# The RMS norm's sums of squares taken on ScalarE from a second, token-major copy of x

## The chip, the cores and the metric

The kernel runs on the eight cores of one Trainium2 chip, the same program on each, with no traffic between them. The time is the device time in microseconds (us) of the slowest core. A core has TensorE (PE: matmuls; PEld: its weight loads), VectorE (DVE), ScalarE (ACT), GpSimd (POOL) and SyncE (SP), which only issues DMAs here. The engines run side by side, each through its own list in order, and meet at semaphores.

## What is computed

x is float32, [4, 128 channels, 128 rows, 512 columns]. One layer, cut to what matters:

```python
ms = mean(square(x), axis=1)                      # over the 128 channels, one number a token
y = x * rsqrt(ms + 1e-6) * g_norm
a, b = split(einsum('oc,bcft->boft', w_in, y) + b_in)   # 512 -> 2 x 256 channels
y = a * sigmoid(b)
y = silu(depthwise_conv3x3(y) + b_dw)             # 256 channels, causal in the columns
out = x + einsum('co,boft->bcft', w_out, y) + b_out
```

## The kernel before, in words

Each core has one image half: 64 rows (plus one from the other half for the convolution). Channels lie on the 128 partitions. Work goes by **fronts** m, two rows or 1024 tokens each: 33 fronts (the first holds one row only), and 32 output pairs. In the main loop, step s (2 to 35) runs front s through the projection, pair s-2 through the convolution and pair s-3 through the output projection. "Front s+1" and the like below are of that step.

Of a front the engines do this:

- **Norm.** The tile xr holds x. ACT squares it into xsq (`square`, L361). PE multiplies the squares with a matrix of ones into p_norm, the right half of the bank p_blk (`sum_squares`, L655, four 128x256 matmuls). DVE scales to the mean and adds the epsilon (`mean_squares`, L535). A small DMA turns the row of means so that each partition holds eight tokens (`gather_ms`, L194), POOL takes the power -0.5 (`inverse_rms`, L302), a DMA writes the result to DRAM (`send_rinv`, L204), and another spreads it to all partitions as rinv_b (`spread_rinv`, L214). POOL multiplies x by it into xn (`normalise`, L310).
- **Projection.** xn is split into a high part (ACT, `xn_high`, L370) and a low part (POOL, `xn_low`, L317). PE multiplies in three passes into p_b and p_a (L642), for each of two channel halves. ACT makes the sigmoid from tanh (L382) and a scale-and-add (L390, `half_up`), and DVE gates (`gate0` L547, `gate1` L562).
- **Convolution.** The first 128 channels go over PE: DMAs move the gated rows y0 into a blocked layout yb (`move_y`, L228, four DMAs), ACT takes the high part (`block_high`, L402), POOL the low part (`block_low`, yb_lo, L325), and PE runs four groups of twelve matmuls (`conv(m, g)`, L699) that share one bank, p_blk. ACT applies silu to each group (`silu_block`, L414). A pair needs yb_lo of its own front and of the next. The other 128 channels go over DVE as taps (L580), with one tap on ACT (`first_tap`, L425).
- **Output.** PE projects (L714, L716), DVE adds the residual (L593), SP stores.

Each engine's order is written out by hand. A step of PE is: project_b(s,0), conv(s-2,0), project_a(s,0), conv(s-2,1), project_out, project_b(s,1), conv(s-2,2), project_a(s,1), conv(s-2,3), project_out, sum_squares(s+3). A step of ACT squares front s+3 between xn_high(s+1) and the second tanh. A step of POOL is normalise(s+1), inverse_rms(s+2), xn_low(s+1), block_low(s). conv waits for the semaphore of yb_lo; projections wait for that of xn_lo.

Of the kernel before, what the change touches and what calls it, by code (L numbers as in the profile page):

```python
# [5 lines left out]
EPS = 1e-6  # L6
KH, KW = 3, 3
HB = 2
ROWS = 2
PH = 2  # L10
Q = 32
G = 128 // Q
# [6 lines left out]
def conv_block(nc, x, g_norm, w_in_t, b_in, w_dw, w_blk, b_dw, b_blk, w_out_t, b_out, out):  # L19
# [7 lines left out]
    NQ = 32  # L27
    CHUNK = PT // (128 // NQ)
# [58 lines left out]
    with ctx:  # L87
# [9 lines left out]
        ones = sb("ones", [128, NQ])  # L97
# [19 lines left out]
        xsq = sb("xsq", [128, 2, PT])  # L117
        ms_row = sb("ms_row", [128, 2, CHUNK])
        ms_sb = sb("ms_sb", [128, 2, TPP])
        rinv = sb("rinv", [128, 2, TPP])  # L120
# [24 lines left out]
        p_norm = p_blk[:, TB:TB + CHUNK]  # L145
# [8 lines left out]
        sq_ready, ms_ready, ms_read = sem("sq_ready"), sem("ms_ready"), sem("ms_read")  # L154
        rinv_ready = sem("rinv_ready")
        ms_moved = [sem(f"ms_moved{i}") for i in range(2)]
# [18 lines left out]
        def _(sp):  # L175
# [70 lines left out]

            load(0)
            load(1)
# [4 lines left out]
            load(2)  # L253
            gather_ms(0)
            gather_ms(1)
            load(3)
            send_rinv(0)
            spread_rinv(0)
            send_rinv(1)
            gather_ms(2)  # L260
            spread_rinv(1)
            load(4)
            gather_ms(3)
            send_rinv(2)
            spread_rinv(2)
            send_rinv(3)
            move_y(0)
# [16 lines left out]
        def _(pool):  # L284
# [11 lines left out]
            def inverse_rms(m):  # L296
                if not valid(m, FRONTS):
                    return
                pool.wait_ge(ms_moved[m % 2], 16 * (m // 2 + 1))
                if m >= 2:  # L300
                    pool.wait_ge(rinv_out[m % 2], 16 * (m // 2))
                nc.gpsimd.tensor_tensor(rinv[:, m % 2, :], ms_sb[:, m % 2, :], neg_half[:, :], ALU.pow  # L302
# [43 lines left out]
            block_low(2)  # L346
            for s in range(3, STEPS):
                normalise(s + 1)
                inverse_rms(s + 2)
                xn_low(s + 1)  # L350
                block_low(s)

        @blk.scalar
        def _(act):
            def square(m):
                if not valid(m, FRONTS):
                    return
# [103 lines left out]
            block_high(1)  # L461
            for s in range(2, STEPS):
# [6 lines left out]
                square(s + 3)  # L469
# [8 lines left out]
        def _(dve):  # L478
# [7 lines left out]
            nc.vector.memset(ones[:, :], 1.0)  # L486
            nc.vector.memset(xsq[:, 0, 0:T], 1.0)
# [40 lines left out]

            def mean_squares(m):
                if not valid(m, FRONTS):  # L530
                    return
                dve.wait_ge(ms_ready, m + 1)
                if m >= 2:
                    dve.wait_ge(ms_moved[m % 2], 16 * (m // 2))
                nc.vector.tensor_scalar(ms_row[:, m % 2, :], p_norm, 1.0 / C, EPS, ALU.mult, ALU.add  # L535
                                        ).then_inc(ms_read, 1)
# [101 lines left out]
        def _(pe):  # L638
# [44 lines left out]
            def conv(m, g):  # L683
# [10 lines left out]
                if g == 0:  # L694
                    pe.wait_ge(ms_read, min(m + FAST + 1, FRONTS))
# [24 lines left out]
            for m in range(FAST):  # L720
                sum_squares(m)
# [5 lines left out]
            sum_squares(4)  # L727
# [53 lines left out]
```

## Time and profile before

| | |
|---|---|
| median of 3 runs (range) | 557.02 us (556.16 to 557.33) |
| the profiled execution: its own time | 556.51 us |
| its span, slowest core (all: 552.2 to 554.7) | 554.7 us |
| PE busy | 515.1 us, 93% |
| DVE busy | 486.6 us, 88% |
| ACT busy | 372.3 us, 67% |
| POOL busy | 277.6 us, 50% |
| mean granted TensorE clock, slowest core | 0.984 |
| DMA | 86.18 MB, queue's packets 64.3% of 16 engines' span |

The profiled execution's time is its span and 1.8 us around it, and it lies 0.5 us under the median. A row of a time view gives the start, the duration, the engine, the line and what was written from what; in square brackets stands how long the engine had been idle and who released it. Busy shares say little of one stage, so rows of one step in the middle of the span are read, and the chain of work that ended last.

### The profile page before, as it was taken

The numbers are of one execution on the slowest core, as the hardware profiler recorded it, in microseconds if no ns is written. First come the engines' busy times: TensorE is split into PE (matmuls) and PEld (weight loads), VectorE is DVE, ScalarE is ACT, GpSimd is POOL, SyncE is SP. The second block draws the span as 40 slices with busy tenths as digits, with TensorE's granted clock in tenths as the row PEclk, the third lists the DMA queues.
The fourth block names the chain that finished last, engine by engine and source line by source line (L and its number), as shares of the span: only waits on it lengthen the run. The fifth ranks groups of instructions, "written<-read, shape, count | busy, mean of one in ns | idle before, by whom it ended". The sixth has DMA issues, their size and how long they took to land.

```text
span 554.7 us, 8338 instructions; the slowest of 8 cores (552.2 to 554.7 us)
## 1 busy us (share of the span) xinstructions
PE 515.1 (93%) x2836; PEld 387.4 (70%) x2836; DVE 486.6 (88%) x520; ACT 372.3 (67%) x435; POOL 277.6 (50%) x140
## 2 busy tenths in 40 slices
PE   2464999999999999999999999999999999999995
PEld 0243777787778777777777777877777777877771
DVE  2675999999999999999999999999999999999994
ACT  3454777776776677776777677776777677766651
POOL 3344565446645555456546554556556554455110
PEclk9986999999999999999999999999999999999998
DMA  6363667677666767677676666776667778765433
GB/s 161 101 158 69 121 146 172 172 191 165 173 168 176 161 150 165 178 188 162 174 165 180 157 152 165 183 190 157 174 166 169 163 154 165 148 132 138 106 84 113
DMA packets 62573, 86.18 MB, mean 155 GB/s; under 512 B 15940, under 2 KB 49348, under 8 KB 62532
## 3 DMA queue, kind: packets, MB, share of 16 engines
q1 hardware_dynamic: 62532, 85.65, 64.3%
q8 instruction: 23, 0.38, 0.3%
q14 instruction: 18, 0.15, 0.1%
HBM read 34.50 MB, written 16.91 MB: 93 GB/s over the span
## 4 chain that ended last, share of the span: by engine, by line
PE 85%; DVE 5%; DMA 4%; POOL 2%; issue 2%; ACT 1%; SPq 0%; DVEq 0%; ACTq 0%; POOLq 0%
PE p_blk L699 31%; PE p_b L642 16%; PE p_a L642 15%; PE p_o L714 10%; PE p_o L716 9%; PE p_blk L655 3%; DVE p_tap L580 2%; DVE zb L510 1%; POOL rinv L302 1%; DMA rinv_b<-rinv_dram 1%; DMA ms_sb<-ms_row 1%; DMA rinv_dram<-rinv 1%; DMA yb<-y 1%; DMA xr<-x 1%; DVE y L547 0%
## 5 line engine op out<-in xcount | busy, mean ns | idle before, releaser
L580 DVE SCALAR_TENSOR_TENSOR p_tap<-y,wdw,p_tap 128x1024 f32<-128x1024 f32 (+1 forms) x240 | 290.2, 1215 | 7.3 <-ACT p_tap L425 2.0
L699 PE MATMUL p_blk<-yb_hi,block_lo 128*128 128x256 f32 x500 | 141.7, 283 | 8.6 <-POOL yb_lo L325 8.6
L699 PE MATMUL p_blk<-yb_hi,block_hi 128*128 128x256 f32 x500 | 141.8, 284 | 0.0
L699 PE MATMUL p_blk<-yb_lo,block_hi 128*128 128x256 f32 x500 | 141.5, 283 | 0.0
L325 POOL TENSOR_TENSOR yb_lo<-yb,yb_hi 128x1024 fp32r<-128x1024 f32 x33 | 72.0, 2183 | 121.5 <-ACT yb_hi L402 121.5
L382 ACT ACTIVATE sig<-p_b,bin_half 128x1024 f32<-128x1024 f32 (+1 forms) x66 | 72.8, 1104 | 63.0 <-PE p_b L642 63.0
L317 POOL TENSOR_TENSOR xn_lo<-xn,xn_hi 128x1024 fp32r<-128x1024 f32 x30 | 72.1, 2404 | 83.0 <-ACT xn_hi L370 83.0
L699 PEld LDWEIGHTS p_blk<-yb_hi,block_lo 128*128 128x128 f32 x500 | 95.3, 191 | 15.5 <-issue 8.5
L699 PEld LDWEIGHTS p_blk<-yb_hi,block_hi 128*128 128x128 f32 x500 | 95.0, 190 | 5.3
L699 PEld LDWEIGHTS p_blk<-yb_lo,block_hi 128*128 128x128 f32 x500 | 95.4, 191 | 0.0
L414 ACT ACTIVATE zb<-p_blk,bblk 128x256 f32<-128x256 f32 x125 | 59.3, 475 | 41.8 <-PE p_blk L699 40.3
L302 POOL TENSOR_TENSOR rinv<-ms_sb,neg_half 128x8 f32<-128x8 f32 x33 | 54.5, 1653 | 46.2 <-DMA ms_sb<-ms_row 46.2
L642 PE MATMUL p_b<-xn_hi,win_lo 128*128 128x512 f32 x130 | 67.9, 522 | 9.3 <-DVE xn_lo L526 5.8
L390 ACT ACTIVATE sig<-sig,half 128x1024 f32<-128x1024 f32 (+1 forms) x66 | 74.5, 1129 | 0.1
L310 POOL TENSOR_TENSOR xn<-xr,rinv_b 128x1024 f32<-128x1024 f32 x30 | 72.2, 2405 | 0.0
L593 DVE SCALAR_TENSOR_TENSOR xr<-p_o,bout_sb,xr 128x512 f32<-128x512 f32 x62 | 46.6, 751 | 27.7 <-PE p_o L716 27.7
L714 PE MATMUL p_o<-s,wout 128*128 128x512 f32 x124 | 66.6, 619 | 3.7 <-ACT s L436 3.7
L716 PE MATMUL p_o<-z,wout 128*128 128x512 f32 x124 | 63.7, 595 | 0.0
L425 ACT ACTIVATE p_tap<-y,wdw 128x1024 f32<-128x1024 f32 (+1 forms) x40 | 37.3, 944 | 33.3 <-DVE z L580 33.3
L642 PE MATMUL p_a<-xn_hi,win_lo 128*128 128x512 f32 x130 | 52.5, 404 | 0.9 <-DVE y L547 0.9
L642 PE MATMUL p_a<-xn_lo,win_hi 128*128 128x512 f32 x130 | 52.1, 401 | 0.0
L642 PE MATMUL p_a<-xn_hi,win_hi 128*128 128x512 f32 x130 | 52.0, 400 | 0.0
(66 smaller groups left out, 669.8 us busy)
## 6 DMA issues: line engine op xcount, KB each, us to landing
yb<-y SPq DMA_DIRECT2D x132, 128.0 KB, 3.6
xr<-x SPq DMA_DIRECT2D x32, 512.0 KB, 4.9
rinv_b<-rinv_dram SPq DMA_DIRECT2D x32, 512.0 KB, 4.9
z<-zb SPq DMA_DIRECT2D x128, 128.0 KB, 2.7
out<-xr SPq DMA_DIRECT2D x28, 512.0 KB, 3.5
out<-xr SPq DMA_DIRECT2D x8, 256.0 KB, 2.4
ms_sb<-ms_row SPq DMA_DIRECT2D x33, 4.0 KB
rinv_dram<-rinv SPq DMA_DIRECT2D x33, 4.0 KB, 2.6
```

The lines of the kernel that those rows point to most:

```text
L302: nc.gpsimd.tensor_tensor(rinv[:, m % 2, :], ms_sb[:, m % 2, :], neg_half[:, :], ALU.pow).then_inc(rinv_ready, 1)
L310: nc.gpsimd.tensor_tensor(xn[:, :], front(m), rinv_b[:, m % 2, :], ALU.mult).then_inc(xn_ready, 1)
L317: nc.gpsimd.tensor_tensor(xn_lo[:, m % 2, :], xn[:, :], xn_hi[:, m % 2, :].bitcast(fp32), ALU.subtract).then_inc(xn_lo_ready, 1)
L325: nc.gpsimd.tensor_tensor(yb_lo[:, s, :, 1:1 + TB], yb[:, :, :], yb_hi[:, s, :, 1:1 + TB].bitcast(fp32), ALU.subtract).then_inc(yb_lo_read ...
L382: nc.scalar.activation(sig[:, h, first:, :], p_b[:, first:, :], ACT.Tanh, bias=bin_half[:, HB + h:HB + h + 1], scale=0.5).then_inc(tanh_re ...
L390: nc.scalar.activation(s, s, ACT.Identity, bias=half[:, 0:1], scale=0.5).then_inc(sig_ready, 1)
L414: nc.scalar.activation(zb[:, m % 2, g, :], conv_bank(n), ACT.Silu, bias=bblk[:, g:g + 1]).then_inc(zb_ready, 1)
L580: last = nc.vector.scalar_tensor_tensor(out=after[:, r:r + n, :], in0=y1[:, at:at + n, kw:kw + T], scalar=wdw[:, kh * KW + kw:kh * KW + kw ...
L642: ins = nc.tensor.matmul(psum, w, v, start=i == 0, stop=i == len(todo) - 1)
L699: last = nc.tensor.matmul(conv_bank(n), w[:, g, dp, dj, :], v[:, (m + dp) % BLOCK_SLOTS, g, dj:dj + TB], start=i == 0, stop=i == len(todo) ...
L714: nc.tensor.matmul(bank, wout[:, 1, :], s1[:, m % 2, r, :, :], start=True, stop=False)
L716: nc.tensor.matmul(bank, wout[:, 0, :], z0[:, m % 2, PH * r:PH * (r + 1), :], start=False, stop=True).then_inc(p_o_ready, 1)
```

## The change

The host hands over x a second time, as x_tok: front by front, with 128 groups of eight tokens on the partitions and the 128 channels of each token in a row (of the first front the missing row is zeros). SP loads it into a new tile xt (`load_tokens`, 512 KB a front, double-buffered). ACT squares each of the eight tokens of all partitions with one ACTIVATE of 128x128 that also writes its sum over the row to one column of ms_sb. So the mean squares are where POOL wants them, with no matmul, no copy out of PSUM and no gathering DMA. POOL does the scaling itself (ms_eps) ahead of the power. The square of front s+3 stands in the same place of ACT's step; inverse_rms is now that of front s+3, not s+2, in the same place of POOL's step, and so are send_rinv and spread_rinv, which SP now issues behind move_y. Loads of xr run one front less ahead. PE's step has no sum_squares, DVE's no mean_squares.

```diff
-            def gather_ms(m):
-                sp.wait_ge(ms_read, m + 1)
-                if m >= 2:
-                    sp.wait_ge(rinv_ready, m - 1)
-                sp.dma_start(ms_sb[:, m % 2, :],
-                             ms_row[0:128:NQ, m % 2, :].rearrange("a (b j) -> a b j", j=TPP)
-                             ).then_inc(ms_moved[m % 2], 16)
+            def load_tokens(m):
+                if m >= 2:
+                    sp.wait_ge(ms_ready, m - 1)
+                sp.dma_start(xt[:, m % 2, :, :], x_tok[m, :, :, :]).then_inc(xt_loaded[m % 2], 16)
...
             for s in range(1, STEPS):
-                if s + 2 >= FAST:
-                    gather_ms(s + 2)
                 store(s - 4)
-                load(s + 4)
-                if s + 2 >= FAST:
-                    send_rinv(s + 2)
+                load(s + 3)
+                load_tokens(s + 4)
                 move_y(s)
-                if s + 2 >= FAST:
-                    spread_rinv(s + 2)
+                send_rinv(s + 3)
+                spread_rinv(s + 3)
                 move_z(s - 2)
...
             def inverse_rms(m):
-                pool.wait_ge(ms_moved[m % 2], 16 * (m // 2 + 1))
+                pool.wait_ge(ms_ready, m + 1)
+                nc.gpsimd.tensor_scalar(ms_eps[:, m % 2, :], ms_sb[:, m % 2, :], 1.0 / C, EPS, ALU.mult, ALU.add
+                                        ).then_inc(ms_scaled, 1)
+                pool.wait_ge(ms_scaled, m + 1)
...
+            inverse_rms(5)
             for s in range(3, STEPS):
                 normalise(s + 1)
-                inverse_rms(s + 2)
+                inverse_rms(s + 3)
                 xn_low(s + 1)
                 block_low(s)
...
             def square(m):
-                act.wait_ge(x_loaded[m % X_SLOTS], 16 * (m // X_SLOTS + 1))
+                act.wait_ge(xt_loaded[m % 2], 16 * (m // 2 + 1))
                 if m >= 2:
-                    act.wait_ge(ms_ready, m - 1)
-                nc.scalar.activation(xsq[:, m % 2, first_token(m):], front(m), ACT.Square).then_inc(sq_ready, 1)
+                    act.wait_ge(ms_scaled, m - 1)
+                for j in range(TPP):
+                    last = nc.scalar.activation(xt[:, m % 2, j, :], xt[:, m % 2, j, :], ACT.Square,
+                                                accum_out=ms_sb[:, m % 2, j:j + 1])
+                last.then_inc(ms_ready, 1)
...
-                nc.vector.tensor_scalar(ms_row[:, m % 2, :], p_norm, 1.0 / C, EPS, ALU.mult, ALU.add
-                                        ).then_inc(ms_read, 1)
...
-                for a in range(128 // NQ):
-                    last = nc.tensor.matmul(p_norm[NQ * a:NQ * (a + 1), :], ones[:, :],
-                                            xsq[:, m % 2, CHUNK * a:CHUNK * (a + 1)], start=True, stop=True)
-                last.then_inc(ms_ready, 1)
...
                 project_out(s - 3, 1)
-                sum_squares(s + 3)
```

ACT in the middle of a step, from the high part of xn (L370) on; xsq holds the squares. Before:

```order
L370 ACTIVATE xn_hi<-xn 128x1024 [waits a_ready,xn_ready]
L361 ACTIVATE xsq<-xr 128x1024 [waits ms_ready,x_loaded1]
L382 ACTIVATE sig<-p_b,bin_half 128x1024 [waits y1_ready,b_ready]
L414 ACTIVATE zb<-p_blk,bblk 128x256 [waits z_moved,blk_ready]
L390 ACTIVATE sig<-sig,half 128x1024 [waits tanh_ready]
L402 ACTIVATE yb_hi<-yb 128x4x256 [waits blk_ready,y_moved]
```

And now:

```order
L368 ACTIVATE xn_hi<-xn 128x1024 [waits a_ready,xn_ready]
L357 ACTIVATE xt,ms_sb<-xt 128x128 [waits ms_scaled,xt_loaded1]
L357 ACTIVATE xt,ms_sb<-xt 128x128 x7
L380 ACTIVATE sig<-p_b,bin_half 128x1024 [waits y1_ready,b_ready]
L412 ACTIVATE zb<-p_blk,bblk 128x256 [waits z_moved,blk_ready]
L388 ACTIVATE sig<-sig,half 128x1024 [waits tanh_ready]
L400 ACTIVATE yb_hi<-yb 128x4x256 [waits blk_ready,y_moved]
```

One ACTIVATE has become eight, each with a second output, ahead of the same followers.

POOL over one step, from xn (L310, normalise) to yb_lo (L325, block_low). Before:

```order
L310 TENSOR_TENSOR xn<-xr,rinv_b 128x1024 [waits xn_lo_ready,rinv_in0]
L302 TENSOR_TENSOR rinv<-ms_sb,neg_half 128x8 [waits rinv_out1,ms_moved1]
L317 TENSOR_TENSOR xn_lo<-xn,xn_hi 128x1024 [waits xn_hi_ready]
L325 TENSOR_TENSOR yb_lo<-yb,yb_hi 128x4x256 [waits yb_hi_ready]
L310 TENSOR_TENSOR xn<-xr,rinv_b 128x1024 [waits xn_lo_ready,rinv_in1]
```

And now:

```order
L303 TENSOR_TENSOR xn<-xr,rinv_b 128x1024 [waits xn_lo_ready,rinv_in0]
L290 TENSOR_SCALAR ms_eps<-ms_sb 128x8 [waits ms_ready]
L295 TENSOR_TENSOR rinv<-ms_eps,neg_half 128x8 [waits rinv_out0,ms_scaled]
L310 TENSOR_TENSOR xn_lo<-xn,xn_hi 128x1024 [waits xn_hi_ready]
L318 TENSOR_TENSOR yb_lo<-yb,yb_hi 128x4x256 [waits yb_hi_ready]
```

The wait ahead of the power was for a DMA and is now for ACT's last square; the front it is for is one later, the place is the same.

SP over one step, from the store to the moves of z (L237 before, L230 now). Before:

```order
L244 DMA out<-xr 128x1024 [waits o_ready]
L185 DMA xr<-x 128x1024 [waits stored1,stored0]
L204 DMA rinv_dram<-rinv 128x8 [waits rinv_in1,rinv_ready]
L228 DMA yb<-y 32x4x256 [waits yb_lo_ready,y0_ready]
L228 DMA yb<-y 32x4x256 x3
L214 DMA rinv_b<-rinv_dram 128x1024 [waits xn_ready,rinv_out1]
L237 DMA z<-zb 128x1x256 [waits p_o_ready,zb_ready]
L237 DMA z<-zb 128x1x256 x3
L194 DMA ms_sb<-ms_row 128x1x8 [waits rinv_ready,ms_read]
```

And now:

```order
L237 DMA out<-xr 128x1024 [waits o_ready]
L181 DMA xr<-x 128x1024 [waits stored0,stored1]
L189 DMA xt<-x_tok 128x1024 [waits ms_ready]
L221 DMA yb<-y 32x4x256 [waits yb_lo_ready,y0_ready]
L221 DMA yb<-y 32x4x256 x3
L197 DMA rinv_dram<-rinv 128x8 [waits rinv_in0,rinv_ready]
L207 DMA rinv_b<-rinv_dram 128x1024 [waits xn_ready,rinv_out0]
L230 DMA z<-zb 128x1x256 [waits p_o_ready,zb_ready]
L230 DMA z<-zb 128x1x256 x3
```

The 512 KB load of tokens stands ahead of the moves of y, and the write of rinv behind them.

## Rows read from the trace of the kernel before

**Rows 1.** Busy time by window: length, engines with instruction counts, clock, DMA share, GB/s.

```profile
64.70:487.33 422.63, 422.63 (x2378) 321.13 (x2377) 389.68 (x392) 307.64 (x359) 233.16 (x110) 1.00 0.69 167
```

**Rows 2.** The chain that ended last, whole: start us, us, what.

```profile
66.29 1.44 PE p_blk L699 x12
```

**Rows 3.** The same chain in the stretch 480 to 525 us.

```profile
486.76 0.57 PE p_blk L655 x8
487.33 1.59 PE p_b L642 x6
488.91 1.44 PE p_blk L699 x12
...
495.07 1.39 PE p_b L642 x6
...
503.79 1.44 PE p_blk L699 x12
```

**Rows 4.** Timeline of PE, first matmul of conv(s-2,0) and last of conv(s-2,1).

```profile
285.26 0.28 PE L699 MATMUL p_blk<-yb_hi,block_lo 128*128 128x256 f32 x1
...
289.39 0.28 PE L699 MATMUL p_blk<-yb_lo,block_hi 128*128 128x256 f32 x1
```

**Rows 5.** Timeline of ACT in the same step.

```profile
289.71 0.47 ACT L414 ACTIVATE zb<-p_blk,bblk 128x256 f32<-128x256 f32 x1 [0.18 <-PE p_blk L699]
290.08 1.05 ACT L370 ACTIVATE xn_hi<-xn 128x1024 fp32r<-128x1024 f32 x1
291.03 1.05 ACT L361 ACTIVATE xsq<-xr 128x1024 f32<-128x1024 f32 x1
293.00 1.12 ACT L382 ACTIVATE sig<-p_b,bin_half 128x1024 f32<-128x1024 f32 x1 [0.92 <-PE p_b L642]
294.43 0.48 ACT L414 ACTIVATE zb<-p_blk,bblk 128x256 f32<-128x256 f32 x1 [0.32 <-PE p_blk L699]
...
295.90 1.06 ACT L402 ACTIVATE yb_hi<-yb 128x1024 fp32r<-128x1024 f32 x1
```

**Rows 6.** Timeline of POOL in the same step.

```profile
286.96 1.64 POOL L302 TENSOR_TENSOR rinv<-ms_sb,neg_half 128x8 f32<-128x8 f32 x1 [1.11 <-DMA ms_sb<-ms_row]
291.20 2.40 POOL L317 TENSOR_TENSOR xn_lo<-xn,xn_hi 128x1024 fp32r<-128x1024 f32 x1 [2.61 <-ACT xn_hi L370]
297.04 2.19 POOL L325 TENSOR_TENSOR yb_lo<-yb,yb_hi 128x1024 fp32r<-128x1024 f32 x1 [3.44 <-ACT yb_hi L402]
```

**Rows 7.** Groups of ACT by shape: xcount, busy us, mean ns, idle before.

```profile
L361 ACT ACTIVATE xsq<-xr 128x1024 f32<-128x1024 f32 x32 | 33.5, 1048 | 7.5 <-DMA xr<-x 7.5
...
L361 ACT ACTIVATE xsq<-xr 128x512 f32<-128x512 f32 x1 | 0.6, 629 | 1.5 <-DMA xr<-x 1.5
...
L445 ACT ACTIVATE sig<-half 128x1 f32<-128x1 f32 x1 | 0.2, 203 | 0.6 <-POOL half L293 0.6
```

**Rows 8.** Groups of POOL by shape, the small ones.

```profile
L302 POOL TENSOR_TENSOR rinv<-ms_sb,neg_half 128x8 f32<-128x8 f32 x33 | 54.5, 1653 | 46.2 <-DMA ms_sb<-ms_row 46.2
...
L289 POOL TENSOR_SCALAR_AFFINE_SELECT eye<-eye 128x32 f32<-128x32 f32 x4 | 0.8, 212 | 0.7 <-POOL eye L286 0.2
```

**Rows 9.** Start of the kernel: yb_lo on POOL and the first convolution it lets go.

```profile
47.61 2.18 POOL L325 TENSOR_TENSOR yb_lo<-yb,yb_hi 128x1024 fp32r<-128x1024 f32 x1
49.90 0.55 PE L699 MATMUL p_blk<-yb_hi,block_lo 128*128 128x256 f32 x1 [8.13 <-POOL yb_lo L325]
```

**Rows 10.** Waits over the whole span: us in total, times, longest.

```profile
DVE xn L520 <- DMA rinv_b<-rinv_dram: 5.1, 3, 2.2
```

**Rows 11.** Timeline of DVE: gate0, which makes y0.

```profile
288.57 1.28 DVE L547 SCALAR_TENSOR_TENSOR y<-p_a,bin_sb,sig 128x1024 f32<-128x1024 f32 x1
```

**Rows 12.** Timeline of SP: issues of the moves of y and of z.

```profile
289.87 3.36 SPq L228 DMA_DIRECT2D yb<-y  x4
...
297.74 1.89 SPq L237 DMA_DIRECT2D z<-zb  x3
```

**Rows 13.** DMA issues of the page: KB each, median us from issue to landing.

```profile
yb<-y SPq DMA_DIRECT2D x132, 128.0 KB, 3.6
```

More of the change, by code:

```diff
@@ L16, with conv_block @@
 TAPS = [(1, 1), (1, 2)] + [(kh, kw) for kh in (0, 2) for kw in range(KW)]
-def conv_block(nc, x, g_norm, w_in_t, b_in, w_dw, w_blk, b_dw, b_blk, w_out_t, b_out, out):
+def conv_block(nc, x, x_tok, g_norm, w_in_t, b_in, w_dw, w_blk, b_dw, b_blk, w_out_t, b_out, out):
     fp32, f32r = mybir.dt.float32, mybir.dt.float32r
@@ L95, in sem @@
             return ctx.enter_context(nc.semaphore(name))
-        ones = sb("ones", [128, NQ])
         neg_half = sb("neg_half", [128, TPP])
@@ L153, in conv_block @@
         stored = [sem(f"stored{i}") for i in range(2)]
-        sq_ready, ms_ready, ms_read = sem("sq_ready"), sem("ms_ready"), sem("ms_read")
+        xt_loaded = [sem(f"xt_loaded{i}") for i in range(2)]
+        ms_ready, ms_scaled = sem("ms_ready"), sem("ms_scaled")
         rinv_ready = sem("rinv_ready")
-        ms_moved = [sem(f"ms_moved{i}") for i in range(2)]
         rinv_out = [sem(f"rinv_out{i}") for i in range(2)]
@@ L245, in store @@
                                  ).then_inc(stored[m % 2], 16)
+            load_tokens(0)
             load(0)
-            load(1)
+            load_tokens(1)
             for dst, src in ((win[:, :], w_in_t), (g_sb[:, :], g_norm), (bin_sb[:, :], b_in),
@@ L252, in _ @@
                 sp.dma_start(dst, src).then_inc(weights_loaded, 16)
[L253 to L256, printed above, removed]
+            load(1)
+            load_tokens(2)
             send_rinv(0)
+            load_tokens(3)
             spread_rinv(0)
             send_rinv(1)
-            gather_ms(2)
+            load(2)
             spread_rinv(1)
-            load(4)
-            gather_ms(3)
             send_rinv(2)
+            load(3)
             spread_rinv(2)
             send_rinv(3)
+            load_tokens(4)
             move_y(0)
@@ L298, in inverse_rms @@
                     return
-                pool.wait_ge(ms_moved[m % 2], 16 * (m // 2 + 1))
+                pool.wait_ge(ms_ready, m + 1)
+                nc.gpsimd.tensor_scalar(ms_eps[:, m % 2, :], ms_sb[:, m % 2, :], 1.0 / C, EPS, ALU.mult, ALU.add
+                                        ).then_inc(ms_scaled, 1)
+                pool.wait_ge(ms_scaled, m + 1)
                 if m >= 2:
                     pool.wait_ge(rinv_out[m % 2], 16 * (m // 2))
-                nc.gpsimd.tensor_tensor(rinv[:, m % 2, :], ms_sb[:, m % 2, :], neg_half[:, :], ALU.pow
+                nc.gpsimd.tensor_tensor(rinv[:, m % 2, :], ms_eps[:, m % 2, :], neg_half[:, :], ALU.pow
                                         ).then_inc(rinv_ready, 1)
@@ L461, in _ @@
             block_high(1)
+            square(5)
             for s in range(2, STEPS):
@@ L468, in _ @@
                 xn_high(s + 1)
-                square(s + 3)
+                if s > 2:
+                    square(s + 3)
                 tanh(s, 1)
@@ L719, in _ @@
             pe.wait_ge(consts_ready, 1)
-            for m in range(FAST):
-                sum_squares(m)
             pe.wait_ge(win_ready, 1)
@@ L752, with by_token @@
     HALF = F // 2
+    FRONTS, TPP = HALF // ROWS + 1, ROWS * T // 128
     x = x.reshape(B, C, F, T // PH, PH).swapaxes(3, 4).reshape(B, C, F, T)
     halves = [x[:, :, :HALF + 1], x[:, :, HALF - 1:][:, :, ::-1]]
+    def by_token(half):
+        rows = np.concatenate([np.zeros_like(half[:, :1]), half], axis=1)
+        return np.ascontiguousarray(rows.reshape(C, FRONTS, 128, TPP).transpose(1, 2, 3, 0))
     w_dw = np.asarray(L0_conv_w_dw).reshape(HB, 128, KH, KW)
@@ L770 @@
     }
-    inputs = [{"x": np.ascontiguousarray(halves[s][b]), **turned[s], **shared} for b in range(B) for s in range(2)]
+    inputs = [{"x": np.ascontiguousarray(halves[s][b]), "x_tok": by_token(halves[s][b]), **turned[s], **shared} for b in range(B) for s in range(2)]
     nc = bacc.Bacc("TRN2", target_bir_lowering=False, num_devices=len(inputs))
@@ L774 @@
                            kind="ExternalInput").ap()
-            for name in ("x", "g_norm", "w_in_t", "b_in", "w_dw", "w_blk", "b_dw", "b_blk", "w_out_t", "b_out")]
+            for name in ("x", "x_tok", "g_norm", "w_in_t", "b_in", "w_dw", "w_blk", "b_dw", "b_blk", "w_out_t", "b_out")]
     out = nc.dram_tensor("out", [C, HALF, T], mybir.dt.float32, kind="ExternalOutput").ap()
```

32 lines of the change are left out of this document (2 added, 30 removed).

## The prediction

> **What bounds the kernel now.** I first read the busy shares over the long middle of the span: over 422.63 us PE is busy for all of it, with a granted clock of 1.00, DVE for 389.68, ACT for 307.64 and POOL for 233.16 us [rows 1]. The chain that ended last says the same: in the middle it runs over PE alone. So the step of the main loop is PE's own work, and I need its length with the norm and without it. The start of conv(s-2,0) marks a step. From 66.29 [rows 2] to 488.91 [rows 3] there are 27 steps: 422.62 / 27 = **15.65 us**. The last squares are those of front 32, so the step that begins at 488.91 has no norm matmuls; it ends at 503.79, after **14.88 us** [rows 3]. The reader can see where the 0.77 us go: the eight norm matmuls take 0.57, and the projection behind them takes 1.59 instead of the 1.39 that another one takes [rows 3]. The trace thus holds a measured PE bound for the changed loop.
>
> **What is removed.** PE: 0.77 us in each of 28 steps, 21.6 us if nothing else becomes late. DVE: one copy out of PSUM a step. DVE's 389.68 us of busy time over 27 steps are 14.4 a step [rows 1], already under 14.88, so this is worth nothing by itself, but keeps DVE off the bound. SP: the gather, of 4 KB and off the chain in the middle.
>
> **What ACT pays.** One square of 1024 columns took 1048 ns, one of 512 took 629 [rows 7]: 0.818 ns a column, so that 128 columns take 629 - 384 x 0.818 = 315 ns. Back to back, the next starts 0.10 us before the one ahead has ended (290.08 + 1.05 against 291.03 [rows 5]); eight bare ones would come every 0.215 us. The trace does not show an ACTIVATE that also writes its sum. The lower bound is that the sum is free. The upper one is a second instruction of the smallest size seen, 203 ns for one column [rows 7], with no overlap anywhere: 0.518 us. With both overlapping as the rows do, it is 0.215 + 0.103 = 0.318. I take **0.33 us** a token column, near this sum, since all neighbours in the trace overlap, and a little for a read that must follow the last element. The eight then take X = 8 x 0.33 + 0.10 = 2.74 us from the first start to the last sum, against 1.05 now.
>
> The trace has no row for the extra read. The Trainium skill, "VectorE: DVE Perf Modes", section "Two Vector instructions with no wait between them", says that on that engine an operation which writes out its accumulator is two instructions; if ACT is built so, the sum by it is the 0.32 to 0.52 above, and 0.215 if not. No row here decides it.
>
> Is ACT's time hidden? Behind the square stands the second tanh, which now waits 0.92 us for PE, then silu of group 2, which waits 0.32 [rows 5]. The extra 1.7 us eat these 1.2 and push the half_up and block_high behind them by some 0.5. PE's next step is not yet touched by that; what it does to the step is in the loop below.
>
> **What POOL pays, and the new loop.** The place that decides is POOL. Now the power (286.96 to 288.60) is long done when xn_lo begins at 291.20, 0.07 after xn_high has ended [rows 5, 6]: its data came from a step before. After the change, the power in the same place is of front s+3, whose squares ACT does in this very step, behind xn_high. Queued behind the waiting power on POOL are xn_low(s+1) and block_low(s), and for yb_lo of the latter PE waits with conv of the next step. This closes a loop, which I add up from one conv(s-2,0) to the next: conv start to silu of group 1, 289.71 - 285.26 = 4.45 [rows 4, 5]; to xn_high 0.37; to the first square 0.95 [rows 5]; the squares X = 2.74; to POOL 0.07; the scaling; again 0.07; the power 1.64; xn_lo 2.40 [rows 6]; yb_lo 2.18; to PE 0.11 [rows 9]. The scaling of 128x8 is not in the trace: between nothing and the 1.65 of the power of the same shape; I take 0.20, as the 212 ns of a plain POOL instruction on 128x32 [rows 8], since a multiply-add is nearer to that than a power. The sum without X is 12.44, with it **15.18 us**. That is over PE's 14.88 and under today's 15.65.
>
> The limits follow. PE stays the bound up to X = 2.44 (0.29 us a column). The step is as long as today at X = 3.21 (0.39). The other way out of the squares, tanh, silu, half_up, block_high, comes to POOL about as early as xn_lo ends, and does not lengthen the loop.
>
> **SP and DMA.** The tokens add 0.52 MB a step. The step moved 167 GB/s x 15.65 us = 2.61 MB in 0.69 x 15.65 = 10.8 us of all engines [rows 1]; at that rate the tokens need up to 2.2 us, and the engines would be busy for 13.0 of 15.18. The load itself is for the next step, so it is hidden; behind it in the queue stand the moves of y. gate0 ends at 289.85 [rows 11], the moves are issued at 289.87 over 3.36 us, and land 3.6 us after an issue [rows 12, 13], about when yb_hi starts at 295.90 [rows 5]. From conv to conv this second loop is 4.59 (gate0's end) + 6.05 + 1.14 (yb_hi) + 2.18 + 0.11 = 14.1 us, with 0.8 us to spare before it meets PE's bound, and 1.1 in my forecast. I cost the contention at nothing within that, since the tokens are issued ahead of the moves. send_rinv and spread_rinv now hold up the moves of z, issued at 297.74 [rows 12]: rinv comes at about 291.03 + 2.74 + 1.98 = 295.8, its write has to land, so the moves go out a microsecond or so late; z is read only in the next step. Nothing on the path.
>
> **The start.** Before step 2, three normalisations on DVE waited 5.1 us for rinv_b [rows 10], and the first conv began at 49.90 [rows 9]. A matmul, a copy and one DMA fall out of that path; three fronts of squares become longer on ACT. Between nothing and 5 us are gained; I take 3.5, as most of the waits should go.
>
> **The sum.** 27 steps x (15.18 - 15.65) = -12.7; step 2, which has no squares in its place, -0.8; the start -3.5. Together -17.0 from the profiled execution's 556.5: **539.5 us**. That execution was 0.5 us under the median of the runs, which is less than the step's uncertainty.
>
> **The rivals.** *PE stays the bound:* the sum costs little, X is 2.4 or less, the step 14.88: 27 x -0.77 = -20.8, -0.8, and -3 to -5 for the start, 530 to 532. For it speaks the step of 14.88 that the trace has; against it the row of 203 ns for an instruction of one column.
>
> *The squares become the bound, slower than before:* if reads and squares don't overlap, 0.47 us a column gives X = 3.86 and a step of 16.30: +17.5 - 4.3 = 569.7. At full 0.518 it is 577. One missing overlap (0.415) gives X = 3.42, 15.86 and 558, about equal. It decides from 0.41 us a column (X = 3.37, step 15.81), where the slower steps have eaten the start's gain. For it: a read of a sum has to wait for the sum. Against it: all ACT rows overlap.
>
> *The moves of y come late:* if the tokens' load pushes them by 1.5 of its 2.2 us, the second loop is 14.1 + 1.5 = 15.6, and the time 556.5 - 1.4 - 4.3 = 551. For it speaks a DMA load of 86%; against it that the load is issued first and the moves wait for gate0 anyway.
>
> A page's rule that speaks for the full gain is in the Trainium skill, "ScalarE: Activation LUTs", section "What ACT_TABLE_LOAD costs": 186 ns and 0.833 ns a column with immediate operands, and 93 ns of overlap. The rows of 1048 and 629 ns agree within 15 ns; by it eight squares without a read come every 200 ns, which is the first rival.
>
> **How the numbers follow.** Forecast, 534 to 546: 0.42. PE bound, under 534: 0.20. Between 546 and 555.5, by the late moves or a partly missing overlap: 0.11. Around today's time: 0.04. Slower: 0.23. About 0.2% is what a measurement can tell here from no change. The range 530 to 568 leaves out the dearest reads (some 0.12) and little below (0.03). Faster 0.73, same 0.04, slower 0.23.
>
> **What would show it.** The start-to-start distance of the squares: 0.33 or not. The distance from one conv(s-2,0) to the next: 15.18. The wait ended by yb_lo ahead of conv on PE, some 0.3 us a step where there is none now; on POOL the scaling waits for ACT and xn_lo for nothing. A wait of yb_hi for DMA would speak for the late moves; no wait of PE at all for the first rival. I would be wrong in kind if PE waited for tanh or silu instead, or if the scaling took over half a microsecond.

## The result: slower, and the profile after

The changed kernel took 578.0 us (median of 4 runs, 573.1 to 582.5) against 557.2 for the kernel before: a ratio of 1.034, 95% interval 1.024 to 1.045. Some executions of any kernel here run in a slower state, among them the one of 582.5 us; the ratios below compare fast executions alone, the medians are of all. The forecast was 539.5, with a range of 530 to 568. The profiled execution took 574.3 us, its span 572.5. The page gives the busy times, and the chain that ended last by engine:

```profile
PE 500.0 (87%) x2572; PEld 385.7 (67%) x2572; DVE 476.1 (83%) x485; ACT 411.2 (72%) x930; POOL 283.5 (50%) x173
...
POOL 38%; issue 34%; PE 16%; DVE 5%; DMA 4%; ACT 2%; POOLq 0%; SPq 0%; ACTq 0%; DVEq 0%
```

PE has less to do, as planned, but the chain has left it. Before, it ran over PE alone in the middle. To see where the time went, the span is cut at the starts of conv(s-2,0), into step 2, step 3 and the 26 steps after them (windows of the changed kernel: length, then the busy time of PE, PEld, DVE, ACT, POOL with instruction counts, granted clock, DMA share, GB/s):

```profile
50.23:70.73 20.50, 13.51 (x73) 11.89 (x73) 9.75 (x9) 9.85 (x12) 6.35 (x4) 0.83 0.47 103
70.73:92.24 21.51, 17.23 (x80) 13.35 (x80) 14.12 (x14) 12.47 (x29) 10.64 (x8) 0.90 0.55 148
92.24:506.41 414.17, 397.78 (x2080) 308.65 (x2081) 367.07 (x353) 323.83 (x735) 227.84 (x131) 0.99 0.74 197
```

The same cuts of the kernel before:

```profile
49.90:66.13 16.23, 14.89 (x80) 12.90 (x81) 9.93 (x11) 8.83 (x11) 6.38 (x4) 0.81 0.41 75
66.13:81.78 15.65, 15.65 (x89) 11.92 (x88) 14.97 (x15) 11.30 (x13) 9.36 (x5) 1.00 0.67 146
81.78:488.75 406.97, 406.97 (x2289) 309.20 (x2288) 375.44 (x379) 295.64 (x345) 223.79 (x105) 1.00 0.70 168
```

Four sums follow. The first conv starts 0.3 us later (50.23 against 49.90; -3.5 was forecast). Step 2 is 4.3 us longer (-0.8 forecast), step 3 is 5.9 longer. The 26 steps take 15.93 us in the mean instead of 15.65, together 7.2 us more, where 15.18 was forecast. That is 17.7 of the 17.8 us between the spans. The steps are no longer alike: between 14.99 and 17.36 us, in no regular order.

**ACT did what was forecast.** Timeline of ACT in a step of the changed kernel:

```profile
288.17 1.05 ACT L368 ACTIVATE xn_hi<-xn 128x1024 fp32r<-128x1024 f32 x1
289.12 0.30 ACT L357 ACTIVATE xt<-xt 128x128 f32<-128x128 f32 x1
289.32 0.19 ACT L357 ACTIVATION_READ_ACCUMULATOR xt<-xt 128x1 f32 x1
289.41 0.30 ACT L357 ACTIVATE xt<-xt 128x128 f32<-128x128 f32 x1
...
291.37 0.19 ACT L357 ACTIVATION_READ_ACCUMULATOR xt<-xt 128x1 f32 x1
291.46 1.10 ACT L380 ACTIVATE sig<-p_b,bin_half 128x1024 f32<-128x1024 f32 x1
```

The sum is a second instruction of 0.19 us that overlaps on both sides. A square and its read come every 0.29 us (0.33 was taken), and X is 291.56 - 289.12 = 2.44 us (2.74 was taken). These rows answer to [rows 5, 7].

**POOL's new order is there too**, as it was written out in the prediction; the rows answer to [rows 6, 8]:

```profile
291.64 0.20 POOL L290 TENSOR_SCALAR ms_eps<-ms_sb 128x8 f32<-128x8 f32 x1 [6.10 <-ACT xt L357]
291.92 1.64 POOL L295 TENSOR_TENSOR rinv<-ms_eps,neg_half 128x8 f32<-128x8 f32 x1
293.52 2.40 POOL L310 TENSOR_TENSOR xn_lo<-xn,xn_hi 128x1024 fp32r<-128x1024 f32 x1
296.09 2.21 POOL L318 TENSOR_TENSOR yb_lo<-yb,yb_hi 128x1024 fp32r<-128x1024 f32 x1 [0.17 <-ACT yb_hi L400]
```

The scaling took the 0.20 us that it was given, and the waits between ACT and POOL are the forecast ones. With X = 2.44 the loop comes to 12.44 + 2.44 = 14.9 us, and only six of the 26 steps lie within 0.3 us of that. So the loop does not explain the other steps.

**The moves of y are late.** Waits of the changed kernel over the span (us in total, times, longest):

```profile
ACT yb_hi L400 <- DMA yb<-y: 48.3, 26, 6.3
...
PEld p_blk L665 <- POOL yb_lo L318: 38.4, 29, 7.4
PE p_blk L665 <- POOL yb_lo L318: 34.8, 20, 8.7
```

yb_hi waited 48.3 us for DMA. The same row of the kernel before:

```profile
ACT yb_hi L402 <- DMA yb<-y: 1.6, 4, 0.6
```

From issue to landing the moves took up to 7.9 us, where they had taken 4.4 at most; the medians rose from 3.6 [rows 13] to 4.7 (page of the changed kernel):

```profile
yb<-y SPq DMA_DIRECT2D x132, 128.0 KB, 4.7
```

In the 26 steps the first move was issued within 0.04 us of the end of gate0 in both kernels, so the moves went out on time and landed late: yb_hi began 7.5 us after gate0 had ended in the mean, against 6.1 before.

**SP's list is held.** Timeline of SP's queue in steps 1 to 3:

```profile
52.11 0.33 SPq L197 DMA_DIRECT2D rinv_dram<-rinv  x1
53.56 0.33 SPq L207 DMA_DIRECT2D rinv_b<-rinv_dram  x1
53.95 0.42 SPq L181 DMA_DIRECT2D xr<-x  x1
54.42 0.42 SPq L189 DMA_DIRECT2D xt<-x_tok  x1
56.62 3.64 SPq L221 DMA_DIRECT2D yb<-y  x4
72.71 0.33 SPq L197 DMA_DIRECT2D rinv_dram<-rinv  x1
74.15 0.33 SPq L207 DMA_DIRECT2D rinv_b<-rinv_dram  x1
74.53 2.72 SPq L230 DMA_DIRECT2D z<-zb  x4
```

SP stood before the write of rinv of front 4 until POOL had made it, at 52.1. Then the spread and two loads, 1.5 MB, went out within 1.3 us, ahead of the moves of y, and yb_hi got its data only at 67.37:

```profile
67.37 1.06 ACT L400 ACTIVATE yb_hi<-yb 128x1024 fp32r<-128x1024 f32 x1 [6.28 <-DMA yb<-y]
```

Next, SP stood from 60.3 to 72.71 before the write of front 5, whose power stands on POOL behind the very yb_lo that was late, with the moves of z waiting behind it in the list.

**The late data slow PE's clock as well.** PE after its wait in step 3:

```profile
62.06 0.28 PE L665 MATMUL p_blk<-yb_lo,block_hi 128*128 128x256 f32 x1
70.73 0.58 PE L665 MATMUL p_blk<-yb_hi,block_lo 128*128 128x256 f32 x1 [6.99 <-POOL yb_lo L318]
71.11 0.42 PE L665 MATMUL p_blk<-yb_hi,block_hi 128*128 128x256 f32 x1
```

PE had stood idle since 63.75. The granted clock was still 1.00 from 66 to 68 us, then 0.57 from 68 to 70, 0.50, the level of 1.2 GHz, from 70 to 74, and 0.72 from 74 to 76. The group of twelve takes 2.9 us (70.73 to 73.65) instead of 1.44 [rows 3].

### The profile page after: what moved, and what is told of

It is laid out like the page before. It is cut to its first block, busy times and chain, and to the rows that moved or that the text cites. A ratio compares the mean times of both kernels' runs of the same rounds, so it can differ in the third digit from the quotient of the medians.

```text
span 572.5 us, 8208 instructions; the slowest of 8 cores (565.3 to 572.5 us)
## 1 busy us (share of the span) xinstructions
PE 500.0 (87%) x2572; PEld 385.7 (67%) x2572; DVE 476.1 (83%) x485; ACT 411.2 (72%) x930; POOL 283.5 (50%) x173
## 4 chain that ended last, share of the span: by engine, by line
POOL 38%; issue 34%; PE 16%; DVE 5%; DMA 4%; ACT 2%; POOLq 0%; SPq 0%; ACTq 0%; DVEq 0%
POOL xn_lo L310 10%; POOL xn L303 10%; POOL yb_lo L318 9%; POOL rinv L295 7%; PE p_blk L665 6%; PE p_a L624 3%; DMA rinv_dram<-rinv 3%; PE p_b L624 2%; DVE p_tap L569 2%; PE p_o L680 2%; PE p_o L682 2%; DVE zb L508 1%; DMA rinv_b<-rinv_dram 1%; POOL ms_eps L290 1%; DMA xt<-x_tok 1%
## 5 line engine op out<-in xcount | busy, mean ns | idle before, releaser
L665 PE MATMUL p_blk<-yb_hi,block_lo 128*128 128x256 f32 x500 | 145.7, 291 | 34.9 <-POOL yb_lo L318 34.8
L665 PE MATMUL p_blk<-yb_lo,block_hi 128*128 128x256 f32 x500 | 143.4, 287 | 0.0
L624 PE MATMUL p_b<-xn_hi,win_lo 128*128 128x512 f32 x130 | 76.1, 585 | 27.1 <-DVE xn_lo L524 24.5
L665 PEld LDWEIGHTS p_blk<-yb_hi,block_hi 128*128 128x128 f32 x500 | 96.7, 193 | 4.1
L665 PEld LDWEIGHTS p_blk<-yb_lo,block_hi 128*128 128x128 f32 x500 | 97.1, 194 | 0.0
L290 POOL TENSOR_SCALAR ms_eps<-ms_sb 128x8 f32<-128x8 f32 x33 | 6.6, 200 | 180.2 <-ACT xt L357 180.1
L357 ACT ACTIVATE xt<-xt 128x128 f32<-128x128 f32 x264 | 77.4, 297 | 8.4 <-DMA xt<-x_tok 8.4
L310 POOL TENSOR_TENSOR xn_lo<-xn,xn_hi 128x1024 fp32r<-128x1024 f32 x30 | 72.0, 2400 | 14.5 <-ACT xn_hi L368 14.5
L400 ACT ACTIVATE yb_hi<-yb 128x1024 fp32r<-128x1024 f32 x33 | 35.0, 1060 | 48.6 <-DMA yb<-y 48.3
L624 PEld LDWEIGHTS p_b<-xn_hi,win_lo 128*128 128x128 f32 x130 | 24.7, 190 | 46.0 <-issue 39.0
L295 POOL TENSOR_TENSOR rinv<-ms_eps,neg_half 128x8 f32<-128x8 f32 x33 | 54.1, 1639 | 2.9 <-POOL ms_eps L290 0.2
```

The source lines that it names most:

```text
L295: nc.gpsimd.tensor_tensor(rinv[:, m % 2, :], ms_eps[:, m % 2, :], neg_half[:, :], ALU.pow).then_inc(rinv_ready, 1)
L310: nc.gpsimd.tensor_tensor(xn_lo[:, m % 2, :], xn[:, :], xn_hi[:, m % 2, :].bitcast(fp32), ALU.subtract).then_inc(xn_lo_ready, 1)
L357: last = nc.scalar.activation(xt[:, m % 2, j, :], xt[:, m % 2, j, :], ACT.Square, accum_out=ms_sb[:, m % 2, j:j + 1])
L624: ins = nc.tensor.matmul(psum, w, v, start=i == 0, stop=i == len(todo) - 1)
L665: last = nc.tensor.matmul(conv_bank(n), w[:, g, dp, dj, :], v[:, (m + dp) % BLOCK_SLOTS, g, dj:dj + TB], start=i == 0, stop=i == len(todo) ...
```

## The experiments

Each ratio stands against runs of the kernel before on the same chip, where its medians were 557.6 us in the first round, 556.4 in the second and 556.8 in the third. "Step" columns are read from one core of one profiled execution, as above, so differences of a tenth of a microsecond are not read. The first conv varied between 48.9 and 54.6 us, so the times carry that too.

| kernel | median us | ratio to before (95%) | step 2 | step 3 | mean of the next 26 |
|---|---|---|---|---|---|
| before | 557.2 | | 16.23 | 15.65 | 15.65 |
| changed | 578.0 | 1.034 (1.024 to 1.045) | 20.50 | 21.51 | 15.93 |
| tokens_behind_y | 557.2 | 0.998 (0.995 to 1.001) | 18.11 | 20.75 | 15.32 |
| rinv_front_back | 566.1 | 1.015 (1.010 to 1.020) | 16.02 | 15.00 | 15.96 |
| no_token_loads | 546.9 | 0.979 (0.975 to 0.984) | 18.30 | 20.70 | 14.96 |
| before_extra_load | 559.0 | 1.003 (1.000 to 1.005) | 15.61 | 15.86 | 15.79 |
| both_orders | 549.8 | 0.987 (0.983 to 0.990) | 16.47 | 15.00 | 15.32 |
| loads_behind_y | 540.6 | 0.973 (0.971 to 0.976) | 16.19 | 14.99 | 14.98 |
| tokens_act_queue | 551.5 | 0.987 (0.984 to 0.989) | not compared | | |
| twelve_squares | 574.5 | 1.032 (1.029 to 1.035) | 18.54 | 20.54 | 16.04 |
| before_loads_behind | 556.5 | 1.000 (0.998 to 1.002) | 15.28 | 15.65 | 15.65 |
| loads_behind_new_rinv | 557.0 | 1.000 (0.998 to 1.002) | 16.90 | 22.55 | 15.32 |
| start_order | 544.9 | 0.979 (0.977 to 0.981) | 16.42 | 15.76 | 14.99 |

### First round: volume or queue?

**tokens_behind_y**

```diff
-                load_tokens(s + 4)
                 move_y(s)
+                load_tokens(s + 4)
```

> The changed kernel with one edit: in SP's loop the load of tokens stands behind the four moves of y instead of ahead of them. The trace of the changed kernel has steps of 15.0 to 17.4 us (mean of 26 steps 15.93), with yb_hi waiting 48.3 us in all for the moves of y, and steps 2 and 3 of 20.5 and 21.5. Theory V (volume: the 512 KB of tokens just ahead of the moves delay them): the waits of yb_hi mostly go, steps near 15.1, about 553 us. Theory Q (queue: SP's list is held by the write of rinv, which now waits for this step's power, so that moves of z, store and loads all come in one bunch ahead of the moves of y): the bunch stays, less 512 KB; at most half of the loss goes, 560 to 568 us, steps 2 and 3 still near 20.

Measured: 557.2 us, steps of 15.32 in the mean, over half of them within 0.1 of 14.9; steps 2 and 3 still 18.1 and 20.8. The waits of yb_hi fell from 48.3 to 26.5 us, not to nothing. The steady part went Theory V's way by two thirds, the first steps Theory Q's way.

**rinv_front_back**

```diff
-            inverse_rms(5)
...
-                inverse_rms(s + 3)
+                inverse_rms(s + 2)
...
                 load_tokens(s + 4)
+                if s + 2 >= 4:
+                    send_rinv(s + 2)
                 move_y(s)
-                send_rinv(s + 3)
-                spread_rinv(s + 3)
+                if s + 2 >= 4:
+                    spread_rinv(s + 2)
```

> The changed kernel with POOL's inverse_rms, and SP's send_rinv and spread_rinv, back at front s+2 and in the places that they had before the change; tokens are still loaded ahead of the moves of y. Theory Q: SP is held no longer, and the loop over the squares and POOL is cut too, so steps fall to PE's 14.9, steps 2 and 3 to about 16: 535 to 540 us. Theory V: the tokens still stand ahead of the moves of y, steps stay at 15.6 and above with waits of yb_hi for DMA: 560 us or more.

Measured: 566.1 us. Steps 2 and 3 are 16.0 and 15.0, just as Theory Q had them, and the other 26 are 15.96, just as Theory V had them; a wait for the moves of y stays:

```profile
ACT yb_hi L401 <- DMA yb<-y: 44.3, 27, 3.2
```

So these are two separate losses: the late power and the list that it holds cost the first two steps, and something else the rest. It also clears the loop over the squares: here the power waits for the squares of a step before, and the steps are no shorter.

**no_token_loads**

```diff
-                if not valid(m, FRONTS):
+                if not valid(m, 2):
                     return
-                if m >= 2:
-                    sp.wait_ge(ms_ready, m - 1)
                 sp.dma_start(xt[:, m % 2, :, :], x_tok[m, :, :, :]).then_inc(xt_loaded[m % 2], 16)
...
-                    last = nc.scalar.activation(xt[:, m % 2, j, :], xt[:, m % 2, j, :], ACT.Square,
+                    last = nc.scalar.activation(junk[:, m % 2, j, :], xt[:, m % 2, j, :], ACT.Square,
```

> The changed kernel with the tokens of fronts 0 and 1 loaded alone; all later squares read these again and write to a tile of their own, so the norm of fronts 2 to 32 is that of wrong tokens, with the same instructions on ACT, POOL, DVE and PE. It takes 16 MB of DMA away and leaves the orders. Theory V: steps at the 15.0 of the loop over squares and POOL, 540 to 545 us. Theory Q: SP is still held by rinv, the moves of y still wait behind z, store and load; 558 to 568 us, steps 2 and 3 above 18.

Measured: 546.9 us; the 26 steps of window 88.98 to 477.96 are 14.96 in the mean and PE is busy for all but 0.2 us of them:

```profile
88.98:477.96 388.98, 388.75 (x2082) 304.83 (x2080) 365.72 (x353) 327.38 (x735) 226.42 (x131) 1.00 0.65 176
```

With the token loads gone, all that is left of the change runs within 0.1 us of PE's bound of 14.88, the loop over squares and POOL included (15.18 was forecast). Steps 2 and 3 keep their 18.3 and 20.7.

**before_extra_load**

```diff
                 load(s + 4)
+                load_tokens(s - 1)
```

> The kernel before with one 512 KB load of tokens a step added behind the load of x, into a tile that nobody reads; all else is as before. Theory V: the moves of y are late here too, steps of 15.9 where they were 15.65, 563 to 567 us. Theory Q: SP is not held, the extra volume is hidden: 556 to 559 us, steps at 15.65.

Measured: 559.0 us, 1.003, steps 15.79 in the mean; most stay at 15.65. The time is Theory Q's, but the moves of y are late here too: they landed 4.3 us after issue in the median, up from 3.6, and yb_hi waited 24.4 us for them. It began 7.0 us after gate0 had ended in the mean; with the other terms of the prediction's second loop (4.59 + 1.14 + 2.18 + 0.11) that makes an estimate of 15.0 us, which a step of 15.65 still covers. In the changed kernel the same sum is 4.59 + 7.5 + 1.14 + 2.18 + 0.11 = 15.5 us, over its bound of 14.88. So the same load in the same place delays the moves in both; in the kernel before it is mostly hidden.

### Second round: what stands ahead in the list

**both_orders** has both first edits.

```diff
+                if s + 2 >= 4:
+                    send_rinv(s + 2)
                 move_y(s)
-                send_rinv(s + 3)
-                spread_rinv(s + 3)
+                load_tokens(s + 4)
+                if s + 2 >= 4:
+                    spread_rinv(s + 2)
```

> The changed kernel with both edits: tokens loaded behind the moves of y, and inverse_rms, send_rinv and spread_rinv back at front s+2 and in their old places. The theory by now: two causes that lie apart. Bunching of large loads ahead of the moves of y costs the steady steps (without most token loads they were 14.9 to 15.0), and SP's list, held by the write of rinv in steps 1 and 2, costs some 9 us once (18.3 and 20.7 us where the old order had 16.0 and 15.0). If so, each edit takes its own part: first steps near 16 and 15, then as with tokens behind y (15.2 in the mean) or better: 545 to 549 us. Rival: the moves of y are late because of the engines' total load, wherever the tokens stand; then steps stay near 15.6: 555 us or more.

Measured: 549.8 us, just over the 545 to 549 expected, steps 2 and 3 of 16.5 and 15.0: there the two edits add up. The mean of 15.32 was no better than with tokens behind y alone, and yb_hi still waited 27.3 us. Part of that has another cause: in ten of the 26 steps the moves were issued 1.0 to 1.9 us after gate0 had ended, since the write of rinv, which now stands ahead of them, waited for its power on POOL. One of these steps:

```profile
147.41 1.28 DVE L537 SCALAR_TENSOR_TENSOR y<-p_a,bin_sb,sig 128x1024 f32<-128x1024 f32 x1 [0.31 <-ACT sig L389]
148.15 1.64 POOL L297 TENSOR_TENSOR rinv<-ms_eps,neg_half 128x8 f32<-128x8 f32 x1
149.81 0.32 SPq L197 DMA_DIRECT2D rinv_dram<-rinv  x1
150.22 2.54 SPq L221 DMA_DIRECT2D yb<-y  x4
```

**loads_behind_y** puts both large loads behind the moves of y.

```diff
                 store(s - 4)
-                load(s + 3)
-                load_tokens(s + 4)
+                if s + 2 >= 4:
+                    send_rinv(s + 2)
                 move_y(s)
-                send_rinv(s + 3)
-                spread_rinv(s + 3)
+                if s + 2 >= 4:
+                    spread_rinv(s + 2)
+                load(s + 3)
+                load_tokens(s + 4)
                 move_z(s - 2)
```

> As the last, and the load of x too stands behind the moves of y and behind the spread of rinv; only the store is ahead of them. If what stands ahead of the moves in SP's list makes them late, no wait of yb_hi for DMA is left and steps are PE's 14.9: 540 to 544 us. If total load does, it is no faster than the other, 545 to 555 us.

Measured: 540.6 us, ratio 0.973 (0.971 to 0.976), the best version. Steps are 14.98 in the mean, 25 of the 26 within 0.5 of PE's 14.88. Its windows:

```profile
81.12:470.67 389.55, 388.11 (x2081) 306.69 (x2080) 365.83 (x353) 328.05 (x735) 228.83 (x131) 1.00 0.76 211
```

The DMA engines are *busier* than in the changed kernel, 0.76 and 211 GB/s against 0.74 and 197, and yet the moves of y land on time, 3.5 us after issue in the median and 4.4 at most. Yb_hi still waited 9.1 us for them in all, where none was expected. So it is not the total load but what was issued just ahead of the moves. Whether it matters that these loads share the moves' queue, or only that they are still in flight, no run here shows.

**tokens_act_queue**

```diff
                 half_up(s, 1)
+                load_tokens(s + 4)
                 block_high(s)
```

Here load_tokens is ACT's, and issued from its DMA queue; rinv is as in both_orders.

> The old places of rinv, and the tokens issued from ACT's own DMA queue, between half_up and block_high, so that in time they come between the moves of y and those of z, but not in their queue. If the order in one queue is the cause, it is at least as good as tokens behind y: 543 to 550 us. If total load is the cause: 555 us or more. ACT pays one issue a step, which its slack covers.

Measured: 551.5 us median of ten runs, ratio 0.987 (0.984 to 0.989), the same as both_orders. Its profiled execution, of 556.3 us, was one of the longer ones, so its steps are not compared; 22 of the 26 lie within 0.1 us of 14.9, and four take 16.4 to 19.2. An extra queue is no better here than a better place in the one. It does not tell a shared queue from loads in flight either, for here too the tokens were issued behind the moves: at 204.46 in one step, with the moves at 200.13 to 202.66.

**twelve_squares**

```diff
+                for j in range(TPP // 2):
+                    last = nc.scalar.activation(junk2[:, m % 2, j, :], xt[:, m % 2, j, :], ACT.Square,
+                                                accum_out=ms_more[:, m % 2, j:j + 1])
                 last.then_inc(ms_ready, 1)
```

> As no_token_loads, with four more squares a front (of the same tokens, sums into a tile nobody reads), so the norm is again that of wrong tokens. The loop over ACT's squares and POOL was 12.44 us + X in the prediction; X goes from 2.44 to 2.44 + 4 x 0.293 = 3.61. Theory of that loop: steady steps of 16.05 to 16.15 us against 14.93, the time near 578 us. Rival: that POOL order is not on the path and PE sets the step: steps stay near 15.

Measured: 574.5 us, steps of 16.04 (16.05 to 16.15 expected; 14.96 in no_token_loads, on which this kernel is built). The chain runs over POOL in every step (start, length, what), and the stretch called issue is POOL's wait for ACT's last square, as the row of POOL's timeline below it shows:

```profile
300.65 7.23 issue
...
307.93 0.21 POOL ms_eps L291
308.14 0.07 issue
308.21 1.64 POOL rinv L296
309.85 2.35 POOL xn_lo L311
...
314.30 2.40 POOL xn L304
```

```profile
307.93 0.20 POOL L291 TENSOR_SCALAR ms_eps<-ms_sb 128x8 f32<-128x8 f32 x1 [7.28 <-ACT junk L361]
```

Twelve squares take 3.61 us in this trace. The loop is real, and its fixed part is 16.04 - 3.61 = 12.43 us, as summed in the prediction (12.44). At X = 2.44 it lies level with PE's 14.88.

### Third round: controls and the start

**before_loads_behind**

```diff
-                load(s + 4)
...
                     spread_rinv(s + 2)
+                load(s + 4)
                 move_z(s - 2)
```

> A control: the kernel before, with one edit, its load of x (front s+4) issued behind the moves of y and the spread of rinv instead of ahead of them. If the gain of loads_behind_y (540.6 us) comes from the norm off PE, and the place of the loads only lets it through, nothing is gained here: PE's steps stay at 15.65 us, 555 to 558 us. Rival: the place of the loads is itself worth 2 to 3%: 540 to 548 us.

Measured: 556.5 us, 1.000 (0.998 to 1.002), every step from the third on 15.65. The 2.7% of loads_behind_y are those of the norm off PE; the place of the loads only lets them through.

**loads_behind_new_rinv**

```diff
                 store(s - 4)
+                move_y(s)
                 load(s + 3)
                 load_tokens(s + 4)
-                move_y(s)
                 send_rinv(s + 3)
```

> The changed kernel with the loads of x and of tokens behind the moves of y, and rinv left as the change has it (front s+3, its power in the loop with the squares, its write ahead of the moves of z). It tells the parts of the loss apart: steady steps of 14.95 to 15.3 us and steps 2 and 3 still of 18 and 20.5 if the held list of SP is a cause of its own: 549 to 553 us. If the place of the loads was all, 541 us and steps 2 and 3 near 16 and 15.

Measured: 557.0 us; steps 2 and 3 of 16.9 and 22.6, and from then on steps of 14.9 and of 15.3 to 16.0 that mostly take turns. The place of the loads was not all. SP in one step shows the other half of it:

```profile
296.78 0.52 SPq L181 DMA_DIRECT2D xr<-x  x1
297.35 0.45 SPq L189 DMA_DIRECT2D xt<-x_tok  x1
299.04 0.33 SPq L197 DMA_DIRECT2D rinv_dram<-rinv  x1
304.00 0.33 SPq L207 DMA_DIRECT2D rinv_b<-rinv_dram  x1
304.42 2.75 SPq L230 DMA_DIRECT2D z<-zb  x4
```

The write of rinv, 4 KB, stands behind 1 MB of loads. SP waits 5.0 us for its landing before it can issue the spread, and the moves of z wait behind that; PE then stood for them:

```profile
PEld p_o L682 <- DMA z<-zb: 28.5, 24, 5.3
```

**start_order**

```diff
             load(1)
+            send_rinv(0)
             load_tokens(2)
-            send_rinv(0)
-            load_tokens(3)
             spread_rinv(0)
             send_rinv(1)
             load(2)
             spread_rinv(1)
+            load_tokens(3)
             send_rinv(2)
...
-            for m in range(FAST):
+            for m in range(FAST - 1):
                 square(m)
...
             sigmoid(0, 0)
+            square(FAST - 1)
```

It also loads the tokens of front 1 ahead of x of front 0.

> loads_behind_y with another order at the start: tokens of fronts 2 and 3 are loaded behind the first write of rinv, and ACT squares front 3 behind the first sigmoid. In all traces with tokens the first write of rinv (4 KB) took 6.7 us to the next issue, against 1.4 in the kernel before; the theory is that it stands behind two 512 KB loads, and that this ate the 3.5 us that the prediction gave the start. If so, xn of front 0 comes at 17 us instead of 20.4 and the first convolution some 2 to 4 us earlier: 536.5 to 539 us. Rival: the start is set by DVE's building of blocks, 540 to 541 us.

Measured: 544.9 us, a miss: the first conv came at 53.79, 3.9 us later than in loads_behind_y. The first write of rinv did take 2.9 us instead of 6.7, and xn of front 0 came at 18.57 instead of 20.44. But the tokens of front 3, now issued late, held up ACT's fourth group of squares, and with it all that stood behind:

```profile
29.60 0.20 POOL L292 TENSOR_SCALAR ms_eps<-ms_sb 128x8 f32<-128x8 f32 x1 [11.29 <-ACT xt L358]
```

That the slow writes cost the start its gain is not shown: no order was found in which they are gone and nothing else is late. Another trace speaks against the first write as the whole cause: in no_token_loads it took 2.8 us, the xn of front 0 came at 18.58, and the first conv still came at 49.98. (The 6.7 us that the expectation gives for all traces with tokens were 4.9 in rinv_front_back.) Nor does a run tell why kernels with the start of the changed one had their first conv anywhere from 49.9 to 54.6 us.

## Why the prediction was wrong, point by point

- **PE's bound of 14.88 us a step** was right: loads_behind_y and no_token_loads run within 0.1 us of it.
- **The price of the squares** was an eighth too high: 0.33 us a column against 0.29; X was 2.44 against 2.74, the scaling 0.20 as taken. The Trainium skill, "VectorE: DVE Perf Modes", section "Two Vector instructions with no wait between them", has the accumulator read as an instruction of its own on VectorE. ACT's trace shows the same for ACT, at 0.19 us. Of the two rows that the prediction set beside the figures of the Trainium skill, "ScalarE: Activation LUTs", section "What ACT_TABLE_LOAD costs", the one of 629 ns is 17 ns off and not within 15.
- **The loop over squares and POOL** was right in place and size (fixed part 12.43 against 12.44). At the measured X it hides level with PE, so the forecast of 15.18 was too long here by 0.3.
- **The step that failed is "SP and DMA".** It said of contention "I cost the contention at nothing within that, since the tokens are issued ahead of the moves". Being issued ahead is the very trouble: the moves of y stand behind the tokens in one queue, landed up to 7.9 us after issue instead of 4.4, and the second loop came to about 15.5 us instead of 14.1. Steps were 15.93 where the rest of the change allows 14.96: 26 x 0.97 = 25 us. The prediction had the right loop, 14.1 us with 0.8 to spare, and a rival for it with steps of 15.6 and 551 us; its steps were near the truth, its chance, a part of 0.11, was far too low. The chance of 0.23 that the prediction gave to a slower kernel was for dear squares, which was not the cause. The prediction reasoned with the mean load of the engines, where the order of the issues decided.
- **"Nothing on the path" for the write and spread of rinv failed as well.** It looked at a steady step, and only at the moves of z. In steps 1 and 2 the same wait on SP held the loads back until they met the moves of y, and then the moves of z for 12 us: with the old place steps 2 and 3 took 16.0 and 15.0 instead of 20.5 and 21.5, 11 us. No step of the prediction walked SP's list through the first steps, where POOL makes rinv later than in the steady order. The slow clock after each long wait of PE lengthened it further.
- **The start's 3.5 us** did not come (the first conv was 0.3 us later). The path lost a matmul, a copy and a DMA, but from the first write of rinv to its spread it took 6.7 us, behind two loads of 512 KB, where it had taken 1.4. The xn of front 0 came at 20.49 us instead of 19.00, and the three normalisations still waited 4.4 us for rinv_b, of 5.1 [rows 10]. Three writes of rinv, of 6.7, 4.0 and 4.4 us, stand on the chain that ended last there. Whether they are the cause stays open, as said above.
- **The rival that the squares become the bound** was wrong for this kernel, since the reads overlap; twelve_squares shows what it would have been: 16.04 us a step.

The sum, then: from the 539.5 forecast to the profiled 574.3 are 34.8 us. The late moves of y gave 26 x (15.93 - 15.18) = 19.5, steps 2 and 3 gave 5.1 and 6.3 (20.50 against 15.4, 21.51 against 15.18), the start 3.8: together 34.7.

## What to carry to other kernels

Work that is taken off the bound engine and paid for with a transfer must be followed through the queue that carries it: ask what small, urgent DMA now stands behind the new large one, and put the large one behind it, since the same megabytes at a higher rate cost a tenth of a microsecond a step in loads_behind_y. A wait in an in-order queue holds all that follows; when its producer moves later, walk the list through the first steps and not only through a steady one. And when a change loses, take its parts one by one before giving it up: this one lost 3.4% as made and won 2.7% with the loads behind the moves and the power, its write and its spread back in their old places.

## What was not expected of the hardware

- A square of 128x128 on ACT with its sum is two instructions, 0.30 and 0.19 us, that overlap so that a pair comes every 0.29 us.
- A DMA of 4 KB between two others of the same queue took 5.0 us (loads_behind_new_rinv) and in the median 6.5 us (rinv_front_back) to land behind 512 KB loads. The median was 1.8 in loads_behind_y, where the write stands ahead of them, and 1.4 in no_token_loads.
- PE stood idle for 7.0 us, to 70.73. The granted clock fell within that wait and was 0.50 until 74 us, and a group of twelve matmuls took 2.9 us instead of 1.44.
